# Attention score maxima: from selecting products to 17 extra rows of the contraction, two units ahead

**Profile.** One profiled execution on the slowest core, in us unless ns is written; L12 is line 12 of the kernel. 1 busy time (PEld: TensorE's weight loads), 2 busy tenths in 40 slices (PEclk: granted clock), 3 DMA queues, 4 the chain that ended last, 5 costly groups with the idle time before them and its releaser, 6 DMA issues.

```text
span 1276.7 us, 29206 instructions
## 1 busy us (share of the span) xinstructions
PE 978.4 (77%) x10976; PEld 852.4 (67%) x10976; DVE 763.3 (60%) x2903; ACT 612.4 (48%) x1483; POOL 481.2 (38%) x435
## 2 busy tenths in 40 slices
PE   2365777777888876767576785888888888889987
PEld 1255677766777765656565674777777777778765
DVE  3655565555457664756556564566666666557764
ACT  2043543454446765656455343545544544454543
POOL 2134343444344644544443232323323342442320
PEclk9577899999999997989888888999999999999998
DMA  3488145234442353345416534552552542347771
GB/s 103 109 186 191 39 108 125 81 95 106 78 93 51 67 116 60 77 91 109 95 45 147 137 87 109 118 113 78 133 124 77 109 100 66 77 108 158 175 158 43
DMA packets 117546, 132.21 MB, mean 104 GB/s; under 512 B 15760, under 2 KB 103840, under 8 KB 111648
## 3 DMA queue, kind: packets, MB, share of 16 engines
q1 hardware_dynamic: 81424, 97.90, 33.8%
q10 hardware_dynamic: 35984, 32.44, 11.2%
HBM read 91.76 MB, written 38.54 MB: 102 GB/s over the span
## 4 chain that ended last, share of the span: by engine, by line
PE 52%; DVE 15%; ACT 11%; DMA 9%; issue 6%; POOL 4%; ACTq 2%; SPq 1%; DVEq 0%; POOLq 0%
PE ps_s L715 28%; DMA c_lo<-ct 6%; PE ps_d L916 6%; PE ps_b L887 4%; PE ps_b L898 3%; PE ps_b L889 3%; PE ps_s L729 3%; PE ps_a L864 3%; DVE m_neg L1362 3%; ACT parts L1031 2%; PE ps_d L926 2%; ACT t L1047 2%; ACT t L978 2%; DVE t L1264 2%; ACT L1052 1%
## 5 line engine op out<-in xcount | busy, mean ns | idle before, releaser
L1141 ACT ACTIVATE probs<-ps_b 128x512 f32<-128x512 f32 x384 | 211.9, 595 | 202.2 <-PE ps_b L889 130.7
L1362 DVE TENSOR_REDUCE m_neg<-ps_a 128x4 f32<-128x512 f32 (+1 forms) x256 | 164.2, 683 | 42.6 <-PE ps_a L864 42.6
L887 PE MATMUL ps_b<-stacks 97*128 97x128 bf16 x1024 | 143.2, 229 | 43.6 <-ACT m_rows L1134 43.3
L1495 POOL TENSOR_TENSOR parts<-t,parts 128x512 bf16<-128x512 f32 x72 | 82.7, 1149 | 230.9 <-DVE parts L1274 230.9
L889 PE MATMUL ps_b<-m_rows,select 128*128 128x128 bf16 x1024 | 142.5, 229 | 0.0
L887 PEld LDWEIGHTS ps_b<-stacks 97*128 97x128 bf16 x1024 | 102.6, 103 | 58.3 <-ACT m_rows L1134 54.8
L864 PE MATMUL ps_a<-stacks 97*128 97x128 bf16 (+1 forms) x1280 | 122.9, 235 | 16.8 <-DVE m_neg L1352 13.0
L916 PE MATMUL ps_d<-probs,values 128*32 128x128 f32 x3072 | 130.5, 290 | 0.0
L1264 DVE SCALAR_TENSOR_TENSOR t<-ps_s,cols_L,parts 128x256 f32<-128x256 f32 (+1 forms) x104 | 45.8, 479 | 107.4 <-ACT parts L1031 107.4
L864 PEld LDWEIGHTS ps_a<-stacks 97*128 97x128 bf16 x1280 | 85.7, 100 | 30.9 <-DVE m_neg L1352 16.7
L889 PEld LDWEIGHTS ps_b<-m_rows,select 128*128 128x128 bf16 x1024 | 105.5, 103 | 0.2
(11 more groups left out here) (180 smaller groups left out, 2929.2 us busy)
## 6 DMA issues: line engine op xcount, KB each, us to landing
q_parts<-parts SPq DMA_DIRECT2D x32, 384.0 KB, 2.8
k_parts<-parts SPq DMA_DIRECT2D x32, 384.0 KB, 2.7
stacks<-q_parts SPq DMA_DIRECT2D x32, 384.0 KB
stacks<-k_parts SPq DMA_DIRECT2D x96, 128.0 KB
stacks<-k_parts SPq DMA_DIRECT2D x32, 384.0 KB
stacks<-q_parts SPq DMA_DIRECT2D x32, 256.0 KB
x_in<-x_after ACTq DMA_DIRECT2D x24, 256.0 KB, 8.2
x_tok<-x_after ACTq DMA_DIRECT2D x24, 256.0 KB, 6.1
```

Of the source, the lines that this page charges most:

```text
L887: nc.tensor.matmul(to, k_stack(i)[0:ROWS, k, (h0 + u) // layer.group, cut], q_stack(i)[0:ROWS, h0 + u, cut], start=True, stop=False)
L1141: nc.scalar.activation(probs[:, (2 * n + f) % 4, :], ps_b[f][:], ACT.Exp, scale=-1.0 if is_masked(n) and f else 1.0).then_inc(*b_out.rise( ...
L1362: nc.vector.tensor_reduce(out=m_neg[:, p, f * (U // 2):(f + 1) * (U // 2)], in_=ps_a[f][:].rearrange("p (h k) -> p h k", h=U // 2), axis=A ...
L1495: nc.gpsimd.tensor_tensor(out=parts[n % 2][0:rows_n, 2, 0:tiles, :], in0=temp(key)[0:rows_n, 0:tiles, :], in1=parts[n % 2][0:rows_n, 1, 0: ...
```

**Starting point.**

- device time, median of 3 (lowest to highest): 1293.12 us (1274.16 to 1294.04)
- profiled execution: device time, span: 1278.46 us, 1276.7 us
- TensorE matmul busy: 978.4 us, 77%
- TensorE weight load busy (overlaps): 852.4 us, 67%
- VectorE busy: 763.3 us, 60%
- ScalarE busy: 612.4 us, 48%
- GpSimd busy: 481.2 us, 38%
- mean granted TensorE clock: 0.914

**Computes.**

```python
# L0 (16 heads of 16; MLP behind), L2 (two key tiles; MLP), L3 are alike; L1 has 32 heads of 8 and 8 key heads
scores = jnp.einsum('bhqd,bhkd->bhqk', q, k) * scale
scores = jnp.where(mask, scores, mask_value)          # L1: scores + encoder_attention_mask[:, :, None, :, :]
attn = jax.nn.softmax(scores, axis=-1)
out = jnp.einsum('bhqk,bhkd->bhqd', attn, v)
out = out.transpose(0, 2, 1, 3).reshape(B, LQ, D)
out = out @ cproj_w + cproj_b
```

**Change tried.** The transposed maxima (a row of ones, 8 high parts, 8 low parts) are copied into rows 96 to 112 of the queries' stack, once for every head of the unit. Rows 97 to 112 of the keys' stack hold ones that pick, for each head, its high and its low part. One score product over 113 rows then gives scores less maxima. Scores for maxima are computed two units ahead in place of one, and the transposed maxima one unit ahead of their use; turned outputs and maxima share one PSUM bank, weighted values have the other. Side steps of the first half of a unit are now ahead of the unit's score products.

```diff
-ROWS = 97
+ROWS, MAX_ROWS = 97, 113
-        found[at].append(key)
+        found[min(at, places - 4) if key[0] == "MK" else at].append(key)
-        def att_bank(key):
-            return ps_d[att_use_of[key] % 2]
+        outputs_place, maxima_place = ps_d[0][:, 0:256], ps_d[0][:, 256:320].bitcast(BF16)
+        values_place = ps_d[1][:, 0:256]
...
 # TensorE
+                    rows_n = 6 * layer.head if layer.float_mask else ROWS
...
                 def turn_maxima(n):
                     pe.wait_ge(m_ready.sem, m_ready.at(n))
-                    d = att_take(("MT", n))
-                    nc.tensor.transpose(d[:, 0:64].bitcast(BF16), m_parts[:, n % 2, :], ident_b[:]).then_inc(
+                    if n >= 1 and not is_masked(n - 1):
+                        pe.wait_ge(mt_out.sem, mt_out.at(n - 1))
+                    if n >= 4:
+                        pe.wait_ge(ot_out.sem, ot_out.at(n - 4))
+                    nc.tensor.transpose(maxima_place, m_parts[:, n % 2, :], ident_b[:]).then_inc(
                         *mt_full.rise(n))
...
-                            nc.tensor.matmul(to, k_stack(i)[0:ROWS, k, (h0 + u) // layer.group, cut],
-                                             q_stack(i)[0:ROWS, h0 + u, cut], start=True, stop=False)
-                            last = nc.tensor.matmul(to, select[:, u, :], m_rows[:, n % 2, :], start=False, stop=True)
+                            last = nc.tensor.matmul(to, k_stack(i)[0:MAX_ROWS, k, h0 + u, cut],
+                                                    q_stack(i)[0:MAX_ROWS, h0 + u, cut])
...
 # turn_outputs
-                    d = att_take(("OT", n))
+                    if n >= 1:
+                        pe.wait_ge(ot_out.sem, ot_out.at(n - 1))
+                    if n + 2 < N and not is_masked(n + 2):
+                        pe.wait_ge(mt_out.sem, mt_out.at(n + 2))
+                    d = outputs_place
...
+                turn_maxima(0)
+                for f in range(2):
+                    scores_for_maxima(1, f)
                 for n in range(N + 2):
-                    if n < N and not is_masked(n):
-                        turn_maxima(n)
-                    if n + 1 < N:
+                    for key in beside[n, 0] if n < N else ():
+                        side_step(key)
+                    if n >= 2:
+                        turn_outputs(n - 2)
+                    if n + 1 < N and not is_masked(n + 1):
+                        turn_maxima(n + 1)
+                    if n + 2 < N:
                         for f in range(2):
-                            scores_for_maxima(n + 1, f)
+                            scores_for_maxima(n + 2, f)
                     if n < N:
-                        for key in beside[n, 0]:
-                            side_step(key)
                         if is_masked(n):
                             turn_scores(n)
                         else:
                             scores_less_maxima(n)
-                    if n >= 2:
-                        turn_outputs(n - 2)
                     if 1 <= n <= N:
                         weighted_values(n - 1)
...
 # ScalarE
+                def keep_maxima(n):
+                    act.wait_ge(mt_full.sem, mt_full.at(n))
+                    i, b, h0 = units[n]
+                    U, rows_n = layer_of(i).unit, MAX_ROWS - PR
+                    of = maxima_place[0:rows_n, :]
+                    nc.scalar.activation(q_stack(i)[PR:MAX_ROWS, h0:h0 + U, b * T:b * T + T],
+                                         of.unsqueeze(1).broadcast_to([rows_n, U, T]), ACT.Copy).then_inc(
+                        *mt_out.rise(n))
...
-                    if n < N and not is_masked(n):
-                        act.wait_ge(mt_full.sem, mt_full.at(n))
-                        nc.scalar.activation(m_rows[:, n % 2, :], att_bank(("MT", n))[:, 0:64].bitcast(BF16),
-                                             ACT.Copy).then_inc(*mt_out.rise(n))
                     if n < N:
                         for key in beside[n, 0]:
                             side_step(key)
+                        if n + 1 < N and not is_masked(n + 1):
+                            keep_maxima(n + 1)
...
-                    if is_masked(n + 1):
-                        maxima_less_scores(n + 1)
                     if n < N:
                         for key in beside[n, 1]:
                             side_step(key)
+                    if is_masked(n + 2):
+                        maxima_less_scores(n + 2)
...
 # VectorE
+                        if is_masked(n - 2):
+                            dve.wait_ge(z_less[f].sem, z_less[f].at(n - 2))
...
 # divide
-                    dve.wait_ge(ot_full.sem, ot_full.at(n))
+                    if n + 3 < N and not is_masked(n + 3):
+                        dve.wait_ge(mt_out.sem, mt_out.at(n + 3))
+                    else:
+                        dve.wait_ge(ot_full.sem, ot_full.at(n))
...
+                def pick_maxima(s, first, sem, step):
+                    to = stacks[s][PR:MAX_ROWS, first * GT:(first + 16) * GT].rearrange("p (o h t) -> p o h t", o=2,
+                                                                                      t=GT)
+                    hi, lo = (ident[PR:MAX_ROWS, PR + c:PR + c + 8].unsqueeze(1).unsqueeze(3).broadcast_to(
+                        [MAX_ROWS - PR, 2, 8, GT]) for c in (1, 9))
+                    nc.vector.tensor_tensor(out=to, in0=hi, in1=lo, op=ALU.add).then_inc(sem, step)
...
-                    if n + 1 < N:
-                        maxima(n + 1)
-                    for h in range(2):
-                        if h == 1 and n >= 2:
-                            divide(n - 2)
-                        for key in beside[n, h] if n < N else ():
-                            side_step(key)
+                    for key in beside[n, 0] if n < N else ():
+                        side_step(key)
+                    if n + 2 < N:
+                        maxima(n + 2)
+                    if n >= 2:
+                        divide(n - 2)
+                    for key in beside[n, 1] if n < N else ():
+                        side_step(key)
...
 # GpSimd
-                        if h == 0 and is_masked(n + 1):
-                            scores_less_maxima(n + 1)
+                        if h == 1 and is_masked(n + 2):
+                            scores_less_maxima(n + 2)
```

More of the change, by code:

```diff
@@ L235, in xattn_program @@
         m_parts = sb("m_parts", [128, 2, 128], BF16)
-        m_rows = sb("m_rows", [128, 2, 128], BF16)
         r_inv = sb("r_inv", [128, 2, 8])
@@ L246, in xattn_program @@
         ident_b = sb("ident_b", [128, 128], BF16)
-        select = sb("select", [128, 8, 128], BF16)
         rows = {("L0", x): sb(f"row_{x}", [128, D]) for x in ("v", "o", "m")}
@@ L298, in is_masked @@
             return 0 <= n < N and layer_of(units[n][0]).float_mask
[L300 to L305, removed]
         halves = [(n, f) for n in range(N) for f in range(2)]
@@ L347, in xattn_program @@
         const_ready = signal("const_ready")
-        const_ready.plan(["eye_b", "select", "mask_f", "count", "bias0", "bias1", "inverse", "ok", "factors"])
+        const_ready.plan(["eye_b", "mask_f", "count", "bias0", "bias1", "inverse", "ok", "factors"])
         cleared = signal("cleared")
-        cleared.plan(["no_max", "v0", "v1", "k0", "k1", "one0", "one1"])
+        cleared.plan(["no_max", "m_one", "v0", "v1", "one0", "one1", "k0", "k1"])
         tanh_ready = signal("tanh_ready")
@@ L636, in stack_keys @@
                             sp.wait_ge(bias_stored.sem, bias_stored.at("ok"))
+                        if i < 2:
+                            sp.wait_ge(cleared.sem, cleared.at(f"k{i}"))
                         row = bias_dram[1 if layer.key_tiles == 2 else 0, g * GT:(g + 1) * GT]
@@ L839, in side_step @@
                             last.then_inc(*s_full.rise(key))
-                def att_take(key):
-                    n = att_use_of[key]
-                    if n >= 2:
[L844 to L847, removed]
                 def scores_for_maxima(n, f):
@@ L858, in scores_for_maxima @@
                         if i < 2:
-                            pe.wait_ge(cleared.sem, cleared.at("one1"))
+                            pe.wait_ge(cleared.sem, cleared.at(f"k{i}"))
                     if n >= 1:
                         pe.wait_ge(a_out.sem, a_out.at((n - 1, f)))
+                    rows_n = 6 * layer.head if layer.float_mask else ROWS
                     for j in range(U // 2):
@@ L864, in scores_for_maxima @@
                         last = nc.tensor.matmul(
-                            ps_a[f][:, j * KT * T:(j + 1) * KT * T], q_stack(i)[0:ROWS, h, cut],
-                            k_stack(i)[0:ROWS, :, h // layer.group, cut] if KT == 2 else
-                            k_stack(i)[0:ROWS, 0, h // layer.group, cut])
+                            ps_a[f][:, j * KT * T:(j + 1) * KT * T], q_stack(i)[0:rows_n, h, cut],
```

(60 more changed lines are left out.)

**Estimate beforehand.** TensorE was taken to bound the kernel, with 52% of the chain that ended last. From 1293 us it took 116 (38, a third of 104, 43 of waits) and added 8 for the copy: 1185 us, range 1105 to 1265.

**Effect.** Run time went up by 2.9%.

The change makes the kernel slower: 1317.66 us (median of 4 runs, 1310.76 to 1326.79) against 1283.98 us before (median of 4, 1274.16 to 1294.04), a ratio of 1.029 with a 95% interval of 1.016 to 1.043. The profiled execution took 1321.2 us with a span of 1319.3 us, 42.6 us more than before. The mean granted TensorE clock fell from 0.914 to 0.869.

A forecast was written before the change was run, and what follows sets the result against it.

The forecast's parts named there:

- The size of the removed work: TensorE, line 889: removing 1,024 selecting products frees 142.5 us busy time; 38 us counted whole, a third of the other 104.
- A product taken out moves all that stands behind it: TensorE's in-order queue: removing a product moves up everything behind it, unless another engine is already later; 73 us booked.
- the sum: Whole kernel: 1293 us less 116 us of gains, plus 8 us for the wider copy; masked layer loses no products.
- Waits that go: TensorE, line 887: maxima prepared a whole unit ahead, so the 43.3 us of waits for copied maxima should go.
- The wide copy: ScalarE: copy grows from 128 columns to 1,024 or 512, 68 us more work, of which 8 us counted as lost.
- The rival: Masked layer: VectorE's score writes wait for TensorE's turning, 117 us if fully exposed, about 1372 us; slower given 0.07.

**Why the prediction was wrong.**

The forecast was 1185 us, faster with a chance of 0.82; the change took 1317.66 us against 1283.98, 1.029 times as long (1.016 to 1.043). The main cause: the 1,024 selecting products taken from TensorE, 65 us of work, shortened nothing, and the new order cost some 43 us by itself. With the selecting products alone left out of the kernel before, it took 1290.52 us against 1284.66, 1.005 times as long; with the new order alone, products and narrow copy kept, it took 1328.64 against 1285.42, 1.037 times. Below, the cost of the clock is an estimate: half of the time in which TensorE was busy while its clock was granted at 1.2 GHz and not 2.4; busy time less that is its work at full clock.

**The size of the removed work: wrong by a factor of two.** The prediction took the selecting products' 142.5 us of busy time from the page. That number is the union of that group's instructions, each shown 0.22 us long, and they alternate with the score products, whose 143.2 us cover nearly the same time: both groups together cover 151 us. What one costs is the distance of the starts. In the kernel before (timeline: start us, us, instruction):

```profile
1179.76 0.22 PE L887 MATMUL ps_b<-stacks 97*128 97x128 bf16 x1
...
1179.82 0.22 PE L889 MATMUL ps_b<-m_rows,select 128*128 128x128 bf16 x1
...
1179.88 0.22 PE L887 MATMUL ps_b<-stacks 97*128 97x128 bf16 x1
...
1179.94 0.22 PE L889 MATMUL ps_b<-m_rows,select 128*128 128x128 bf16 x1
```

That is 0.06 us each, 61 us for 1,024, and the work at full clock fell by 65 us. The prediction booked 38 us whole and a third of the rest, 73 us: close to the true size, by luck of the discount.

**"A product taken out moves all that stands behind it": the step that failed.** From TensorE's half of the chain that ended last, the prediction concluded that its queue moves up by what is taken out, and counted 73 us of gain for the products. Left out by themselves they were worth nothing (1.005, 1.001 to 1.008). In the profiles without and with them TensorE's work is 68 us less, its idle time 29 us more and the cost of its lower clock 55 us more. Between its pieces of the chain the queue waits for VectorE, ScalarE and DMAs, and it reaches those waits earlier when it has less to do; that this is how the time went is read from the profiles.

**The clock was not in the sum at all.** In the kernel before the granted clock stood at 2.4 GHz from 837 to 1120 us, TensorE 86% busy. With the products left out it fell to 1.2 GHz twelve times between 870 and 1100 us, and in that stretch TensorE had stood idle for 1.6 to 3.7 us twelve times, mostly just before a fall; in the kernel before there were three such gaps, of about 2.1 us, between 870 and 1115 us, and no fall. The change fell ten times in that stretch, for instance right after the 2.8 us gaps ahead of the turned outputs that end at 884.6, 935.4 and 1041.3 us. That more gaps bring the falls is read from their order in time; no run held the gaps and changed the clock. The Trainium skill, "TensorE: Matmul & The Clock Gate", section "A second HAM failure mode: psum-queue depth-cycling", tells of a kernel whose TensorE idles briefly between groups of matmuls, so that the clock swings between its two levels and throughput is lost; the trace agrees, with a mean clock of 0.914 before and 0.869 after.

**Waits that go: right, and replaced.** The prediction gained 43.3 us of waits for the copied maxima by the longer lead, and they did go, to 0.0. But TensorE's idle time as a whole rose from 298 to 353 us: the turned outputs, now early in the queue, wait 44.7 us for divided outputs and 37.3 us for copied values. With the outputs turned late again the kernel took 1303.54 us.

**The wide copy: right in size.** Forecast 68 us more of ScalarE, measured 102.2 less 35.4, 67 us; 1,024 columns took 1.01 us, the estimate was 1.0. Of these the prediction counted 8 us as lost. What the copy costs in the new order no run parts from the products: with the products and the narrow copy back, TensorE's waits for copied values were 11.3 us in place of 37.3, and it had more work. In the old order it costs much: with the copy widened there, products kept, the kernel took 1344.26 us, 1.045 times as long (1.040 to 1.049). This is what the order buys: contraction and wide copy in the old order 1335.08 us, the new order with products and narrow copy 1328.64, both changes 1317.66.

**The rival was right in kind, with too small a chance.** The prediction gave a slower kernel 0.07, by a loop through VectorE and TensorE in the masked layer, 117 us if fully exposed. The layer went from 342 to 377 us, by 35; VectorE waits 72.2 us for the turned scores. With a third pair of score buffers, which opens that loop, the layer took 363 us and the kernel 1305.85, with the outputs turned late the layer took 357, with both 351. So these two places hold 26 of the 35 us, by one profiled run each. The loop shows in TensorE's clock more than in its idle time, which hardly changed in the layer (83.6 and 86.1 us). Its busy time rose from 258 to 291 us with no product added: some 27 us of that is the lower clock (0.84 in place of 0.89), and some 6 us more work at full clock. For the work a candidate is that the change also cut the layer's products for the maxima from 97 rows to 48: at full clock the first of them starts 0.09 us later behind a product over 128 rows, and so does the product over 128 rows behind the last.

**Not foreseen, and only read from the trace: the stacks.** Scores two units ahead need the next group's queries and keys a unit earlier, while their loads still start only when the group two back is done. In the last layer, L3 (four units a group), TensorE stood idle 22.8 us ahead of the first scores of a group, against 3.8 us before. One such wait (timeline of the change; the last load is issued at 1207.27):

```profile
1207.27 0.49 SPq L635 DMA_DIRECT2D stacks<-key_bias  x1
...
1218.85 1.01 PE L854 MATMUL ps_a<-stacks 97*128 97x128 bf16 x8 [5.10 <-issue]
```

The profile names no releaser for it; that it is the loads is argued from the program, and no run tried it. What in L2 and L3 is due to such waits and what to less work, no run parts either.

**What to carry to other kernels.**

Price an instruction of a pipelined engine by the distance of the starts, not by its group's union, and do not book its removal as time before it is clear what the engine does with the time: here it waited and was granted a lower clock, and 65 us of work less were worth nothing. Work moved further ahead needs one more buffer for all that it overwrites, and its inputs earlier by as much; look for the ring of "written only after read" that a longer lead closes. Try such a change in parts: the shorter work, the wider copy and the new order, each alone, took 1.005, 1.045 and 1.037 times as long as before, and only by that was it plain that none of them gained.

**What was not expected of the hardware.**

Taking 1,024 small matmuls out of the kernel before left it 1.005 times as long (1.001 to 1.008), with the granted clock at 0.866 to 0.878 in its runs, against 0.906 to 0.920 in those of the kernel before. Gaps of 1.6 to 3.7 us in TensorE's work stood ahead of the falls. Put the other way, in the new order the same products cost 11 us in the medians for 62 us of work, with the copy made narrow again. And products over 48 rows between products over 128 took longer than over 97: 0.09 us at each change from one to the other, at full clock.
